# A four-block image network on eight cores: depthwise taps folded into TensorE products, shifted planes written from one product, and one row copy and eight fillers moved into the attention

## The chip, the cores and the metric

The kernel runs on one Trainium2 chip as eight copies, one per core, each on one image of 128 channels by 32 by 32 pixels. The cores do not talk to each other. The metric is the device time, in microseconds (us), of the slowest core. On each core the matrix engine (TensorE, PE in the rows; its weight loads are PEld), VectorE (DVE), ScalarE (ACT), GpSimd (POOL) and the DMA queues of SyncE (SP) run their own instruction streams and meet only at semaphores.

## The reference

Four blocks follow each other on `x` of shape (8, 128, 32, 32):

```
L0: linear attention (q, k, v, normed), 1x1, then two 3x3 convolutions: x = h * x + x
L1: three dilated depthwise+pointwise convs give Fp1, Fp2, Fp3 (16 channels)
    M = softmax(Fp2^T Fp3, axis=-1)          # 1024 x 1024
    x = x + conv1x1(Fp1 M^T)
L2: y = norm of x over all of (C, H, W), * gn_w + gn_b, mean over 2x2 -> 16 x 16
    y, gate = split(w_in y); y = silu(depthwise3x3(y))
    rows, cols = bidirectional scans of y; y = 0.5*(rows + cols)*sigmoid(gate)
    x = x + bilinear upsample(w_out y)
L3: h = relu(bn(w1 x))                        # 32 channels
    off = conv3x3(h, woff) + boff             # 18 offsets and 9 masks per pixel
    h = sum over 9 taps of w2 * mask * bilinear(h, pixel + offset)
    out = relu(bn(w3 relu(bn(h))) + x)
```

## The kernel before, in words

The order on every engine is written out by hand; `S["name"]` is a semaphore that one engine raises and another waits for. An instruction at the head of an engine's stream that waits holds back all that stands behind it there.

**Attention of L1.** `scores(t)` makes 128 rows of the 1024 x 1024 score matrix (two products of 512 columns) and `maximum(t)` on VectorE reduces them to a row maximum, 1.2 us each, eight in all. The 1024 queries are then done in two halves, g = 0 and 1. `maxrow(g)` turns four negated maxima into a row of `f2`; ScalarE copies the high part (L654) and VectorE the low part (`low_row`, L864). Only then `transposed(g, j)` runs eight times: a product of transposed scores, whose exponential ScalarE takes (L659), two PSUM banks deep. `values(g, half)` (L444) multiplies four exponentials with `f1T`. In the first half the last four `scores` and `maximum` are still under way between these steps. `running(b, n)` (L464) issues n products whose result nobody reads; the text calls them fillers. The first half has none.

**L2.** After the second half, VectorE takes statistics of `x2` (L887, L891), two tiny products with `mean` spread them over the partitions, and a chain of one-column instructions ends in `y0` (L909), the normed and pooled image, 128 x 256. TensorE multiplies it by `winY` and `winG`; ScalarE copies the first into the padded `ypad`, once straight and once transposed for the column scan; VectorE makes the depthwise convolution in nine steps over `ypad` (L915, and L918 eight times). Then a sigmoid and a product give `y2`, products with `wd` and `wv` (L516, L517) and the sigmoid `dl` (L685) feed the two scans (L929, L930), and `wout` (L522) the upsampling `x3` (L952).

**L3.** `w1T` is `w1` four times side by side, so one product gives the 32 channels four times. It is applied to `x2` early and to `x3` late, and added up in PSUM. Each of the four copies is then written, normed and rectified, to `S4` at its own shift (0 or 1 rows, 0 or 1 columns): five writes on ScalarE (L701) and three pairs on VectorE (L963, L971), each on 32 partitions.

```
S4[s, y:y + HR, 1 - dx:W + 1 - dx]   # group grp: dy, dx = divmod(grp, 2)
```

From `S4` come the offsets (`offsets(h)`, L533; four products on 32 output partitions each), turned by `offset_columns(h)` (L541) to pixels on partitions; VectorE makes the gather indices `ix` from them in ten steps (L981 to L999). Nine transposes of `S4` (L553) give the table of 2x2 neighbourhoods, which is copied to `quads` and stored to DRAM by one DMA (L232). GpSimd waits for that DMA and for `ix`, and then issues 72 gathers, nine taps by eight blocks of 128 pixels (L283).

```
for h in range(2): for each block t, tap k: indirect DMA table -> G[:, k, t, :]
parts = ... (((0, 4), (4, 8)) if k < TAPS - 1 else ((0, 4), (4, 6), (6, 8)))
```

VectorE weighs, sums and transposes each part as it lands (L1018, L1021, L1024), TensorE multiplies each tap by its weights, and a short tail writes the output.

Of the kernel before, what the change touches and what calls it, by code (L numbers as in the profile page):

```python
# [8 lines left out]
ALU = mybir.AluOpType  # L9
# [5 lines left out]
N = H * W  # L15
# [23 lines left out]
        ("coT", C), ("den", 1), ("winY", C), ("winG", C), ("dwk", 9), ("wd", C), ("wv", C), ("wout", C),  # L39
        ("w1T", C), ("woff", 4 * 32), ("w2K", TAPS * CB), ("w3T", C), ("base", T * 18), ("sum4", CB),  # L40
# [16 lines left out]
def build(nc, x, first, rest, convs, table, out):  # L57
    with ExitStack() as ctx:
# [80 lines left out]
        p2, y0, y1, y2, es, gate, dl, bb, sf, sr, ss, yg = (temp(NP) for _ in range(12))  # L139
# [4 lines left out]
        gs = sb("gs", [128, 8])  # L144
        ypad = sb("ypad", [128, h2 + 2, w2 + 2])
# [9 lines left out]
        offT = sb("offT", [128, T, 27])  # L155
# [12 lines left out]
        wq = bank(3)[:, 0:T * 36].rearrange("p (t k g) -> p t k g", t=T, k=9)  # L168
        G = sb("G", [128, TAPS, T, 128])
        w2d = sb("w2d", [128, TAPS, 128])  # L170
# [12 lines left out]

        S = {}
        for n in ("x_in wa_in wt_in c_in zeroed wh wl xh xl kvt_ps kvt_sb ksq krn kn q_ps qh ql qsq qss_ps norm "
                  "kv_ps kv_sb ks_ps ksr_sb agg_ps den rden dcol_ps rrow_ps scol_ps z_sb m2_ps rvr_sb m2_sb u_ps num mul ah al c1_ps hh hl "
                  "c2_ps x1 x1h x1l consts bias_ps bnv bnr krt gn_rt tap_ps Ya Yv f_ps fh fl f1T_ps f1T_sb s_ps mx "
                  "nmh nml nmrow_ps nmrow nmlow st_ps e pv_ps U z_ps rec zr x2 stats pooled stat gn_ps dev gnv gn "
                  "y0 yw_ps ypad gate y1 es y2 dv_ps dl scan_in scan yg z2_ps zp up rs res w1_ps s4a s4t s4v "
                  "tab_ps quads_a quads_v table_in off4_ps off4 offT_ps w2d "  # L190
                  "offT ixs wt1 em wq ix corner gw sm flip conv_ps h3 w3_ps o ob stored").split():
            S[n] = ctx.enter_context(nc.semaphore("s_" + n))
        parts = [(k, a, b) for k in range(TAPS) for a, b in (((0, 4), (4, 8)) if k < TAPS - 1 else ((0, 4), (4, 6), (6, 8)))]
# [24 lines left out]
        ACT_SHIFTS = (2, 3)  # L218
# [7 lines left out]
        def _(sp):  # L226
            sp.dma_start(xin[:], x).then_inc(S["x_in"], 16)
            sp.dma_start(cstage[0], convs[:, 0:9 * C]).then_inc(S["c_in"], 16)

            sp.wait_ge(S["quads_a"], 2)  # L230
            sp.wait_ge(S["quads_v"], 1)
            sp.dma_start(table.rearrange("(t p) c -> p t c", p=QP), quads).then_inc(S["table_in"], 16)  # L232
# [5 lines left out]
        def _(pool):  # L238
# [10 lines left out]
            g.memset(nm[:].bitcast(F32), 0.0).then_inc(S["zeroed"], 1)  # L249
            g.memset(mean[:], 1.0 / C).then_inc(S["zeroed"], 1)  # L250
            for buf in (ypad, af, ab, S4):
                g.memset(buf[:], 0.0).then_inc(S["zeroed"], 1)


# [8 lines left out]
            g.memset(w2d[:], 0.0).then_inc(S["w2d"], 1)  # L263
# [14 lines left out]
            pool.wait_ge(S["table_in"], 16)  # L278
            for n, (k, a, b) in enumerate(parts):
                if k == 0:  # L280
                    pool.wait_ge(S["ix"], a // HT + 1)
# [5 lines left out]
        def _(pe):  # L287
# [178 lines left out]
            for t in range(HT + 1):  # L466
                if t >= 2:
                    running(5, 2)
                scores(t)
# [676 lines left out]
```

## Time and profile before

| | us |
|---|---|
| median of 3 runs (lowest, highest) | 246.88 (244.54, 247.55) |
| the profiled execution, its own time | 246.05 |
| span of its slowest core, core 0 | 244.2 |
| spans of the other cores | 238.4 to 242.5 |

The profiled execution lies 1.85 us above the span of its slowest core and 0.83 us under the median. All times in the rows count from the start of a core's span. A filler shows as busy TensorE, so TensorE's busy share says little here. The granted clock is a share of 2.4 GHz: 1.00 is 2.4 GHz and 0.50 is 1.2 GHz. A product in 4-byte floats shows as two records.

### The profile page before, as it was taken

To read this page: it belongs to the slowest core of one execution; us is meant where nothing else is said; L and a number is where in the kernel's file an instruction comes from. 1 tells how busy PE (TensorE), PEld (TensorE's weight loads), DVE (VectorE), ACT (ScalarE), POOL (GpSimd) and SP (SyncE) were. 2 spreads that over 40 slices of the span, in tenths; PEclk is the share of its full clock that TensorE was granted. 3 is DMA by queue.
4 is the path that set the end of the run, shared out by engine and by line. 5 is a ranking of instruction groups with operands and counts; after the bars stand their busy time and mean duration, and the time that the engine had idled before them with its cause. 6 is when DMAs were issued, how large, how long until landed. Compare 5 with 4: busy or idle time off the path is not lost.

```text
span 240.6 us, 1648 instructions; the slowest of 8 cores (238.4 to 244.2 us)
## 1 busy us (share of the span) xinstructions
PE 130.3 (54%) x541; PEld 83.9 (35%) x541; DVE 112.3 (47%) x238; ACT 55.1 (23%) x112; POOL 82.1 (34%) x100
## 2 busy tenths in 40 slices
PE   0499879999999899987977710102012021020230
PEld 0597757777653534555654410000000000000010
DVE  0574590132587941073759573335433453345432
ACT  2485130201657345534014410000000000000002
POOL 9100000000000000035004047777777777777700
PEclk9999979999999957997799975555555555555555
DMA  6910000000000000000000032211111211111102
GB/s 193 283 64 0 3 1 0 0 3 1 0 0 0 0 0 3 0 0 0 0 3 0 30 80 55 56 55 55 55 55 55 55 55 55 55 55 55 55 11 87
DMA packets 4488, 9.18 MB, mean 38 GB/s; under 512 B 1280, under 2 KB 2432, under 8 KB 4352
## 3 DMA queue, kind: packets, MB, share of 16 engines
q0 software_dynamic: 2304, 4.72, 6.8%
q10 hardware_dynamic: 576, 2.39, 3.1%
q1 hardware_dynamic: 1600, 1.97, 3.1%
q8 instruction: 4, 0.07, 0.1%
q14 instruction: 4, 0.03, 0.1%
HBM read 7.96 MB, written 1.11 MB: 38 GB/s over the span
## 4 chain that ended last, share of the span: by engine, by line
PE 40%; DVE 22%; issue 18%; POOL 9%; DMA 5%; ACT 4%; DVEq 0%; SPq 0%
PE psum L365 12%; POOL G L283 9%; DVE kvt L1021 6%; PE psum L293 4%; DVE G L1018 4%; PE psum L392 4%; DMA wa<-in_first 3%; PE psum L436 2%; DVE mx L852 2%; PE psum L444 2%; PE psum L403 2%; DMA quad_table<-work 2%; PE psum L299 2%; DVE E L1024 1%; PE psum L464 1%
## 5 line engine op out<-in xcount | busy, mean ns | idle before, releaser
L283 POOL DMA_INDIRECT G<-quad_table,ix x72 | 68.1, 946 | 29.3 <-issue 19.2
L564 PE MATMUL psum<-E,w2d 128*128 128x256 f32 x16 | 9.7, 712 | 74.6 <-issue 74.6
L1018 DVE TENSOR_TENSOR G<-G,psum 128x512 f32<-128x512 f32 (+1 forms) x19 | 12.5, 660 | 50.4 <-DMA G<-quad_table,ix 50.4
L259 POOL TENSOR_TENSOR work<-x 128x256 f32<-128x256 f32 x2 | 1.4, 716 | 99.3 <-DVE x L885 99.3
L564 PEld LDWEIGHTS psum<-E,w2d 128*128 128x128 f32 x16 | 4.0, 312 | 79.7 <-issue 79.7
L365 PE MATMUL psum<-attn,c 128*128 128x512 f32 x108 | 28.3, 426 | 3.1 <-ACT c L619 2.7
L365 PEld LDWEIGHTS psum<-attn,c 128*128 128x128 f32 x108 | 21.5, 200 | 9.4 <-issue 3.4
L718 ACT ACTIVATE kvt<-psum,bnb,bns 128x256 f32<-128x256 f32 x1 | 0.6, 565 | 92.6 <-PE psum L564 92.6
L464 PE MATMUL psum<-xs,identr 128*128 128x512 f32 x60 | 18.6, 432 | 0.6 <-DVE work L929 0.6
L1021 DVE TENSOR_REDUCE kvt<-G 128x128 f32<-128x512 f32 (+1 forms) x19 | 18.5, 973 | 0.6
L464 PEld LDWEIGHTS psum<-xs,identr 128*128 128x128 f32 x60 | 11.5, 196 | 4.6 <-DVE work L929 1.0
L852 DVE TENSOR_REDUCE mx<-psum 128x1 f32<-128x1024 f32 x8 | 9.5, 1220 | 2.1 <-PE psum L415 2.1
L293 PE MATMUL psum<-wkvq,xs 128*128 128x256 f32 x24 | 5.5, 421 | 9.0 <-DVE xs L731 9.0
L392 PE MATMUL psum<-x1p,wf 128*96 128x512 f32 x36 | 9.1, 411 | 0.0
L436 PE MATMUL psum<-f 96*128 96x512 f32 x16 | 7.9, 554 | 1.2 <-DVE f L864 0.9
L275 POOL TENSOR_TENSOR res<-x 128x512 f32<-128x512 f32 x2 | 2.6, 1292 | 17.1 <-DVE x L952 17.1
L293 PEld LDWEIGHTS psum<-wkvq,xs 128*128 128x128 f32 x24 | 5.2, 328 | 9.0 <-DVE wkvq L731 9.0
L840 DVE COPY Y<-psum 32x512 f32<-32x512 f32 (+3 forms) x9 | 5.9, 654 | 2.3 <-PE psum L392 2.0
L392 PEld LDWEIGHTS psum<-x1p,wf 128*96 128x96 f32 x36 | 5.9, 164 | 3.0
L803 DVE SCALAR_TENSOR_TENSOR attn<-psum,wt,attn 128x512 fp32r<-128x512 f32 x2 | 1.4, 749 | 11.5 <-ACT attn L626 11.5
L436 PEld LDWEIGHTS psum<-f 96*128 96x128 f32 x16 | 3.7, 246 | 8.0 <-issue 3.3
L415 PE MATMUL psum<-f 96*128 96x512 f32 x16 | 6.1, 479 | 0.5 <-DVE mx L852 0.5
(218 smaller groups left out, 225.1 us busy)
## 6 DMA issues: line engine op xcount, KB each, us to landing
G<-quad_table,ix POOLq DMA_INDIRECT x72
wt<-in_rest ACTq DMA_DIRECT2D x1, 1120.0 KB, 12.6
G<-in_convs SPq DMA_DIRECT2D x1, 576.0 KB, 11.7
G<-in_convs ACTq DMA_DIRECT2D x1, 576.0 KB, 13.5
quad_table<-work SPq DMA_DIRECT2D x1, 576.0 KB, 4.3
xin<-in_x SPq DMA_DIRECT2D x1, 512.0 KB, 5.9
wa<-in_first ACTq DMA_DIRECT2D x1, 385.0 KB, 6.3
out_x<-res SPq DMA_DIRECT2D x1, 256.0 KB
```

What stands on the lines that cost most here:

```text
L283: pool.indirect_dma_start(G[:, k, t, :], None, table, bass.IndirectOffsetOnAxis(ap=ix[:, TAPS * t + k:TAPS * t + k + 1], axis=0)).then_inc ...
L293: m = mm(out, lhsT(i), rhs(j), start=start and n == 0, stop=stop and n == 2)
L365: m = mm(bank(banks[h]), cw[:, i, tap * C:(tap + 1) * C], attn[:, j, dy + HR * h:dy + HR * h + HR, dx:dx + W], start=n == 0, stop=n == 26)
L392: m = mm(bank(3 * h + n)[0:96, :], wf[:, i, dx].rearrange("p y r -> p (y r)"), x1p[:, part, image_rows(h), c0:c0 + W], start=dx == 0 and p ...
L415: m = mm(bank(b + h), f2[:, 128 * t:128 * (t + 1)], half_of(f3, h), start=True, stop=True)
L436: mm(softmax_bank(9 * g + 1 + j), f3[:, 128 * j:128 * (j + 1)], half_of(f2, g), start=True, stop=True)\
L464: mm(bank(b), identr[:], half_of(xs[:, 0, :], 0), start=True, stop=True)
L564: mm(bank(2)[:, 0:T * CB], w2d[:, k, :], flipped[k], start=k == 0, stop=k == TAPS - 1).then_inc(S["conv_ps"], 1)
L840: v.tensor_copy(Y[s, i, to, :], image(bank(3 * h + n)[s, :], W)[:, fr, :]).then_inc(S["Yv"], 1)
L852: v.tensor_reduce(mx[:, t:t + 1], bank(b, 2), AX_X, ALU.max).then_inc(S["mx"], 1)
L1018: v.tensor_tensor(four, four, wq[:, a:b, k, :].unsqueeze(3).to_broadcast([128, b - a, 4, CB]), ALU.mult).then_inc(S["gw"], 1)
L1021: v.tensor_reduce(part.rearrange("p (t c) -> p t c", c=CB), four.rearrange("p t g c -> p t c g"), AX_X, ALU.add)\
```

## The change

**Attention.** The low row of the first half is copied right after the maxima that it needs, ahead of the fifth maximum; eight fillers are put into the first half. On VectorE, at the first half's start, before:

```order
L852 TENSOR_REDUCE mx<-psum 128x1 x4
L857 TENSOR_SCALAR nm<-mx 128x4
L859 SCALAR_TENSOR_TENSOR nm<-mx,nm 128x4
L852 TENSOR_REDUCE mx<-psum 128x1
L864 CAST f<-psum 1x512
L852 TENSOR_REDUCE mx<-psum 128x1 x3
```

and now, where `mx` are the maxima, `nm` their negatives and `f` the queries with the copied row:

```order
L921 TENSOR_REDUCE mx<-psum 128x1 x4
L926 TENSOR_SCALAR nm<-mx 128x4
L928 SCALAR_TENSOR_TENSOR nm<-mx,nm 128x4
L933 CAST f<-psum 1x512
L921 TENSOR_REDUCE mx<-psum 128x1 x4
```

The copy has moved ahead of one maximum. On TensorE, from `maxrow(0)` (the rows on `identr,nm`) to the first half's last `transposed`, before:

```order
L425 MATMUL psum<-identr,nm 65x128 x4
L415 MATMUL psum<-f 128x512 x2
L436 MATMUL psum<-f 128x512 x2
L415 MATMUL psum<-f 128x512 x2
L436 MATMUL psum<-f 128x512 x2
L415 MATMUL psum<-f 128x512 x2
L436 MATMUL psum<-f 128x512 x2
L444 MATMUL psum<-E,f1T 32x512 x4
L436 MATMUL psum<-f 128x512 x2
```

and now, its first twelve rows (L451 is `scores`, L472 `transposed`, L500 the filler):

```order
L461 MATMUL psum<-identr,nm 65x128 x4
L451 MATMUL psum<-f 128x512 x2
L500 MATMUL psum<-xs,identr 128x512 x3
L472 MATMUL psum<-f 128x512
L500 MATMUL psum<-xs,identr 128x512
L472 MATMUL psum<-f 128x512
L451 MATMUL psum<-f 128x512 x2
L472 MATMUL psum<-f 128x512
L500 MATMUL psum<-xs,identr 128x512
L472 MATMUL psum<-f 128x512
L451 MATMUL psum<-f 128x512 x2
L472 MATMUL psum<-f 128x512
```

Three fillers stand ahead of the first `transposed`, and one behind the first, third, fifth, seventh and eighth.

**Folded taps.** `wy` holds, per tap, `winY` times that tap's depthwise weight (two GpSimd products at the start of the kernel), so that nine accumulated TensorE products over the padded `y0p` make projection and depthwise convolution at once. `ypad`, its two copies and the nine VectorE steps go. The transposed half is made by reading `y2` transposed in the `wd` and `wv` products, which become four products on 64 x 64 blocks. The norm is computed around a pivot, the mean of the first half image, so that one product of two columns spreads both moments.

**Shifted planes.** `w1` is scaled by the norm's factor and transposed on chip in the attention (one transpose, one tiny product, two ScalarE copies). `plane` gives each of the four copies its own shifted place in PSUM; `biases` fills it with the bias inside the image and nought at its border, `squeezed` adds the product of `x2` early and of `x3` late. Rows come in three chunks, and one rectifying write per chunk on all 128 partitions makes `S4`. On TensorE, from the product of the statistics (L566) to the products with `wv` (`y0p` is the padded image, `G` holds `wy`):

```order
L566 MATMUL psum<-mv,mean 128x1
L515 MATMUL psum<-inside,b1row 32x510 x4
L521 MATMUL psum<-x,w1f 32x14x32 x2
L521 MATMUL psum<-x,w1f 32x15x32 x2
L500 MATMUL psum<-xs,identr 128x512 x2
L572 MATMUL psum<-gs,mean 128x2
L500 MATMUL psum<-xs,identr 128x512 x6
L577 MATMUL psum<-y0p,G 128x256 x9
L579 MATMUL psum<-y0p,wt 128x256
L500 MATMUL psum<-xs,identr 128x512 x3
L584 MATMUL psum<-work,wt 64x256
```

where before stood:

```order
L501 MATMUL psum<-mv,mean 128x1
L503 MATMUL psum<-gs,mean 128x1
L464 MATMUL psum<-xs,identr 128x512 x4
L507 MATMUL psum<-work,wt 128x256
L508 MATMUL psum<-work,wt 128x256
L511 MATMUL psum<-x,wt 128x512 x2
L464 MATMUL psum<-xs,identr 128x512 x12
L516 MATMUL psum<-work,wt 128x256
```

The nine products and the bias and plane products have come in; the fillers are fewer and stand elsewhere.

**Table, indices, end.** The table is stored by three DMAs as its pieces are ready, the eight fillers ahead of the offsets go, the copy of the turned offsets and one rounding step go from the index chain, and the last tap's last part is one block instead of two. The core of the diff:

```
+            def plane(c, g, inner):
+                dy, dx = divmod(g, 2)
+                r0, r1 = CHUNKS[c]            # ((0, 15), (15, 25), (25, 34))
...
+            def biases(c):
+                for g in range(4):
+                    out, ones_in = plane(c, g, False)
+                    mm(out, b1row[0:1, 32 * g:32 * g + 32], ones_in, start=True, stop=False)
+            def squeezed(c, img, stop):
+                for g in range(4):
+                    out, rows = plane(c, g, True)
+                    m = mm(out, w1f[:, 32 * g:32 * g + 32], img[:, rows, :], start=False, stop=stop)
...
+                if t == 2:
+                    pe.wait_ge(S["w1s"], 1)
+                    nc.tensor.transpose(bank(0)[:, 0:128], w1s[:], w("ident")).then_inc(S["w1c_ps"], 1)
...
+            pe.wait_ge(S["w1c"], 2)
             maxrow(0)
...
             scores(HT + 1)
+            running(4, 3)
             for j in range(T):
                 transposed(0, j)
+                if j not in (1, 3, 5):
+                    running(4, 1)
...
             pe.wait_ge(S["y0"], 1)
+            for tap in range(TAPS):
+                m = mm(y1, wy[:, tap, :], y0p[:, tap // 3:tap // 3 + h2, tap % 3:tap % 3 + w2], start=tap == 0, stop=tap == TAPS - 1)
...
+            pe.wait_ge(S["x2"], 2)
+            for c in (1, 2):
+                biases(c)
+                squeezed(c, x2, False)
+            running(4, 6)
             pe.wait_ge(S["yg"], 2)
             mm(bank(0)[:, 0:NP], w("wout"), yg, start=True, stop=True).then_inc(S["z2_ps"], 1)
+            running(4, 8)
+            for c in range(3):
+                pe.wait_ge(S["rs"], 4 if c else 2)
+                squeezed(c, x3, True).then_inc(S["w1_ps"], 1)
...
-            running(3, 8)
-            pe.wait_ge(S["s4a"], 5)
-            pe.wait_ge(S["s4v"], 3)
+            pe.wait_ge(S["s4a"], 1)
+            quad_tiles(0)
+            pe.wait_ge(S["s4v"], 1)
             offsets(0)
+            pe.wait_ge(S["s4a"], 2)
+            quad_tiles(1)
+            quad_tiles(2)
...
 ScalarE
+            for c in (0, 2):
+                act.wait_ge(S["w1_ps"], c + 1)
+                r0, r1 = CHUNKS[c]
+                a_(S4f[:, QS * r0:QS * r1], bank(1 + c)[:, 0:(r1 - r0) * QS], ACT.Relu).then_inc(S["s4a"], 1)
...
 VectorE
             negated(0)
-            maximum(HT)
             low_row(0)
-            for t in range(HT + 1, T):
+            for t in range(HT, T):
                 maximum(t)
```

The constants `wt` grow by 503 columns (`winY` loses 64, the nine repeated tap weights add 567), 251 KB.

## Rows read from the trace of the kernel before

**Rows 1.** Groups by line, core 0: count, busy us, mean ns, idle before.

```profile
L283 POOL DMA_INDIRECT G<-quad_table,ix x72 | 68.1, 946 | 30.8 <-issue 21.6 <-DMA quad_table<-work 9.2
```

**Rows 2.** Stretches of core 0: busy us by engine; `PEclk` third from last.

```profile
84.00:85.00 1.00, 0.08 (x1) 0.11 (x2) 0.94 (x3) 0.06 (x1) 0.00 (x0) 1.00 0.00 0
...
94.00:96.00 2.00, 2.00 (x11) 0.92 (x4) 0.00 (x0) 0.27 (x1) 0.00 (x0) 0.53 0.00 0
...
113.00:114.00 1.00, 0.06 (x1) 0.06 (x1) 0.85 (x3) 0.82 (x2) 0.68 (x2) 0.50 0.00 0
```

**Rows 3.** Timeline of core 0, attention's halves: start, us, instruction.

```profile
83.47 0.59 ACT L654 ACTIVATE f<-psum 1x512 fp32r<-1x512 f32 x1 [0.26 <-PE psum L425]
...
84.08 0.69 DVE L864 CAST f<-psum 1x512 fp32r<-1x512 f32 x1
...
89.00 1.94 PE L444 MATMUL psum<-E,f1T 128*32 128x512 f32 x8
...
93.14 0.59 ACT L654 ACTIVATE f<-psum 1x512 fp32r<-1x512 f32 x1 [0.36 <-PE psum L425]
...
96.70 1.79 ACT L659 ACTIVATE E<-psum 128x512 f32<-128x512 f32 x3
...
98.98 1.06 PE L444 MATMUL psum<-E,f1T 128*32 128x512 f32 x8
...
106.33 0.60 ACT L668 ACTIVATE kvt<-psum 128x512 f32<-128x512 f32 x1 [2.21 <-PE psum L455]
```

**Rows 4.** Timeline of core 1, the same two instructions of its second half.

```profile
90.63 0.59 ACT L654 ACTIVATE f<-psum 1x512 fp32r<-1x512 f32 x1
...
102.70 0.60 ACT L668 ACTIVATE kvt<-psum 128x512 f32<-128x512 f32 x1 [2.21 <-PE psum L455]
```

**Rows 5.** A stretch of core 1, columns as in rows 2.

```profile
90.00:96.00 6.00, 5.58 (x31) 2.39 (x31) 0.69 (x1) 4.81 (x10) 0.00 (x0) 1.00 0.01 3
```

**Rows 6.** Timeline of core 0, from the normed image to the scan's output product.

```profile
113.36 0.53 DVE L909 TENSOR_SCALAR work<-work,gs 128x256 f32<-128x256 f32 x1
...
122.28 0.59 PE L516 MATMUL psum<-work,wt 128*128 128x256 f32 x2
...
122.91 0.47 ACT L685 ACTIVATE work<-psum,wt 128x256 f32<-128x256 f32 x1 [1.86 <-PE psum L516]
...
127.17 0.70 PE L522 MATMUL psum<-work,wt 128*128 128x256 f32 x2 [0.90 <-DVE work L937]
...
127.52 2.22 PE L464 MATMUL psum<-xs,identr 128*128 128x512 f32 x8
```

**Rows 7.** Timeline of core 0, from the shifted planes to the first gather.

```profile
131.65 4.03 ACT L701 ACTIVATE S<-psum,bnb,bns 32x512 f32<-32x512 f32 x5 [3.19 <-PE psum L528]
...
132.15 1.13 PE L528 MATMUL psum<-x,wt 128*128 128x512 f32 x2 [0.61 <-DVE x L952]
...
136.04 1.07 PE L533 MATMUL psum<-S,wt 128*32 128x512 f32 x8 [0.91 <-DVE S L971]
...
138.94 0.39 SPq L232 DMA_DIRECT2D quad_table<-work  x1
...
140.91 0.24 DVE L999 TENSOR_SCALAR ix<-ixf,wt 128x36 uint32<-128x36 f32 x1
...
142.65 1.13 POOL L283 DMA_INDIRECT G<-quad_table,ix  x1 [9.21 <-DMA quad_table<-work]
```

**Rows 8.** Timeline of core 0, weighing late gathered parts, 512 and 256 elements.

```profile
229.11 0.69 DVE L1018 TENSOR_TENSOR G<-G,psum 128x512 f32<-128x512 f32 x1 [2.78 <-DMA G<-quad_table,ix]
...
234.16 0.42 DVE L1018 TENSOR_TENSOR G<-G,psum 128x256 f32<-128x256 f32 x1 [1.26 <-DMA G<-quad_table,ix]
```

**Rows 9.** DMA issues of core 0: KB, us from issue to landing.

```profile
wt<-in_rest ACTq DMA_DIRECT2D x1, 1120.0 KB, 13.5
...
out_x<-res SPq DMA_DIRECT2D x1, 256.0 KB, 2.5
```

**Rows 10.** Timeline of core 0, first reader of `wt` on TensorE.

```profile
27.40 3.61 PE L299 MATMUL psum<-wt,rcol 128*128 128x128 f32 x16
```

More of the change, by code:

```diff
@@ L228, in _ @@
             sp.dma_start(cstage[0], convs[:, 0:9 * C]).then_inc(S["c_in"], 16)
[L230 to L232 removed]
+            tiles = table.rearrange("(t p) c -> p t c", p=QP)
+            for n, (a, b) in enumerate(PIECES):
+                if n == 1:
+                    sp.wait_ge(S["quads_v"], 1)
+                else:
+                    sp.wait_ge(S["quads_a"], n // 2 + 1)
+                sp.dma_start(tiles[:, a:b, :], quads[:, a:b, :]).then_inc(S["table_in"], 16)
             sp.wait_ge(S["ob"], 4)
@@ L507, in _ @@
-            mm(bank(4)[:, 0:NP], w("winY"), y0, start=True, stop=True).then_inc(S["yw_ps"], 1)
-            mm(bank(5)[:, 0:NP], w("winG"), y0, start=True, stop=True).then_inc(S["yw_ps"], 1)
-            for h in range(2):
-                mm(bank(1 + h), w("w1T"), half_of(x2[:].rearrange("p a b -> p (a b)"), h), start=True, stop=False)
-            for tap in range(TAPS - 1):
-                pe.wait_ge(S["y1"], tap + 1)
-                running(3, 2 - tap % 2)
-            pe.wait_ge(S["y2"], 1)
@@ L516, in _ @@
-            mm(bank(6)[:, 0:NP], w("wd"), y2, start=True, stop=True).then_inc(S["dv_ps"], 1)
-            mm(bank(7)[:, 0:NP], w("wv"), y2, start=True, stop=True).then_inc(S["dv_ps"], 1)
-            running(3, 5)
-            pe.wait_ge(S["scan"], 1)
-            running(3, 4)
+            mm(bank(0)[:, 0:1], mean[:], mv0[:, 0:1], start=True, stop=True).then_inc(S["pivot_ps"], 1)
+            biases(0)
+            pe.wait_ge(S["x2"], 1)
+            squeezed(0, x2, False)
+            running(5, 2)
@@ new lines, in _ @@
+            running(6, 3)
+            pe.wait_ge(S["y2"], 1)
+            rows, cols = slice(0, INNER), slice(INNER, 128)
+            for b, name in ((6, "wd"), (7, "wv")):
+                mm(bank(b)[rows, 0:NP], w(name)[rows, rows], y2[rows], start=True, stop=True)
+                mm(bank(b)[cols, 0:NP], w(name)[cols, cols], image(y2[cols], w2).rearrange("p a b -> p b a"),
+                   start=True, stop=True).then_inc(S["dv_ps"], 1)
+            pe.wait_ge(S["x2"], 2)
+            for c in (1, 2):
+                biases(c)
+                squeezed(c, x2, False)
@@ L530, in offsets, with quad_tiles @@
+            def quad_tiles(n):
+                for t in range(*PIECES[n]):
+                    m = nc.tensor.transpose(bank(5 + n)[0:QP, (t - PIECES[n][0]) * 128:(t - PIECES[n][0] + 1) * 128],
+                                            S4f[:, QP * t:QP * (t + 1)], w("ident"))
+                m.then_inc(S["tab_ps"], 1)
             def offsets(h):
@@ L717, in _ @@
+            for h in range(2):
+                act.wait_ge(S["ixs"], 7 * h + 1)
+                a_(em[:, HT * h:HT * h + HT, :], turned(h)[:, :, 18:27], ACT.Sigmoid).then_inc(S["em"], 1)
+            act.wait_ge(S["consts"], 19)
             act.wait_ge(S["conv_ps"], TAPS)
```

242 lines of the change are left out of this document (118 added, 124 removed).

## Prediction

> **What bounds the kernel now.** I read the list of cores first: core 0 ends last, 1.7 us behind the next, and the profiled execution takes 246.05 us against its span of 244.2. So its trace carries the sum. Then the groups by line: 72 gathers keep GpSimd 68.1 us busy with 21.6 us of issue between them, 89.7 us in a row [rows 1]. They are untouched, all they depend on comes ahead of them, and every microsecond by which the first gather starts earlier is a microsecond of the span. The first starts at 142.65 [rows 7]. The chain of waits before it runs through three places that the change touches: the attention, the norm with its depthwise steps, and the way from the shifted planes to the table.
>
> The stretches show what the attention's first half suffers from. TensorE is busy for 0.08 of the microsecond from 84, while VectorE runs a maximum and the low row; the granted clock then falls, and is still 0.53 on average from 94 to 96 [rows 2]. The price is on the rows: the same `values` product takes 1.94 us in that half and 1.06 in the second [rows 3]. Halving the clock doubles what scales with it, so 512 columns cost 0.88 at full clock and 1.76 at half, with 0.18 fixed; 256 columns cost 0.44. A second fall comes at 113, where TensorE is idle again [rows 2], but there VectorE's nine steps are the chain.
>
> **The attention.** The first half goes from one row copy on ScalarE to the next, 83.47 to 93.14: 9.67 us [rows 3]. The low row started at 84.08, behind a maximum; now it starts with ScalarE's copy at about 83.47 and ends near 84.15. The last `scores` ahead of it still ends near 84.0, and three fillers of at most 0.28 (eight took 2.22 [rows 6]) bring the first `transposed` to about 84.7. With no such gap left, and a filler per step, I expect the clock to hold. Then ScalarE sets the pace: eight exponentials at 0.60 (three in 1.79 [rows 3]), 4.8, half a microsecond into them, another half for `values` between them. The next row product needs seven of the eight, so the next copy starts near 90.75: 2.4 saved. Nothing saved and 3.2 (no `values` in the way) are the ends. The four maxima now queued behind the low row start 1.3 late, but four of them end by 89, a microsecond before they are asked for; `scores` in between wait for them 0.2 at worst.
>
> The second half gains too. Core 0 takes 13.19 from copy to `z`'s last copy, 93.14 to 106.33 [rows 3]; core 1, whose clock stood at 1.00 by then [rows 5], takes 12.07 [rows 4]. That is 1.1, on core 0; the other cores' lack of it leaves core 0 last all the same. Together **-3.5**.
>
> **The norm and the taps.** From the start of `y0` to the sigmoid `dl` are 113.36 to 122.91, 9.55 us [rows 6]. What goes: a projection at half clock, two copies and nine VectorE steps in a row. What comes: `y0` 0.58, nine products of 256 columns at 0.44, 3.96 and 0.18, a sigmoid and a product from PSUM at 0.47 each, and from the `wd` product to its reader 0.63 (122.28 to 122.91). That is 6.3, 6.4 with hand-overs: 3.15 saved. The pivot takes one product's round trip of about 0.6 off the norm and puts two small steps in: 0.4 saved, between 0 and 0.8. TensorE must be there in time: ahead of the spread of the moments stand a bias and a plane product of four pieces each, which as four column groups take about 1.0 together (four of 512 took 1.07 [rows 7]), so 2.0 and two fillers from about 108.4, done by 111 when the moments are. Six fillers then reach to 112.8, and `y0` is done near 113.5.
>
> Behind `dl` nothing changes for 4.26 us up to `wout` (127.17 [rows 6]). But TensorE now does the `wd` and `wv` products (0.9), four groups of 340, 320, 306 and 256 columns (2.1, and up to 0.7 fixed) and six fillers (1.5): counted from `y2`, that ends 0.3 later than the scan. So `wout` is 3.15 + 0.4 - 0.3 = **-3.25**.
>
> The four 64 x 64 products run as two pairs in my sum: the nearest row has four products on different output partitions of one bank at once [rows 7].
>
> The Trainium skill speaks against that (TensorEngine Tiling (Array Packing), Restrictions and Gotchas): row tiles cannot access the same PSUM bank at once, and each pair here is two row tiles in one bank. No row of this trace shows such a pair.
>
> **From the planes to the first gather.** From the first of ScalarE's five writes to the first gather are 131.65 to 142.65, 11.0 [rows 7]. The five took 4.03; they become one write per chunk. The second half of `x3` comes at 132.15 [rows 7], half a microsecond behind that first write, and sets the new chain: chunk 1 0.73 on TensorE, a write of 340 columns 0.5, chunk 2 and three transposes in between, offsets from about 133.75. From the offsets to `ix` took 136.04 to 141.15 [rows 7], 5.1; the copy and the rounding step that go are about 0.3 and 0.25, so `ix` is ready at 138.3. The table is later. Its six other tiles are transposed behind the offsets, copied by 136.3, and the last two DMAs go at 136.35 and 136.75. The whole store took 3.7 from issue to gather [rows 7], one of 256 KB 2.5 to land [rows 9]; the second piece lands at 138.85, and the third, half its size, half a microsecond on. I take 139.4 for the first gather, with 138.9 and 140.45 (the full 3.7 for the last piece) as ends: **-3.25**. The fillers that go here leave TensorE idle for no longer than about 0.7.
>
> **The end.** The last part is 128 elements per partition instead of 256. Weighing takes 0.69 at 512 and 0.42 at 256 [rows 8], so 0.13 less at 128, in three such steps: **-0.4**. One more part costs nothing: it fits between two gathers.
>
> **At nothing.** `wt` grows from 1120 to 1371 KB; at its own rate that adds 3.0 to 13.5 [rows 9], landing near 18, and TensorE first reads it in earnest at 27.4 [rows 10]; if its cover went, it would cost what exceeds that. `wy` is some 3 us on GpSimd, idle until the pooling. Scaling and turning `w1` falls into TensorE's and ScalarE's idle time during the first maxima; uncovered it is about 1.
>
> **The sum.** 3.5 + 3.25 + 3.25 + 0.4 = 10.4; 246.05 - 10.4 = 235.65, so **235.6**. The profiled execution lies 0.8 under the median, inside the 3 us over which three runs spread, so I leave it there.
>
> **Rivals.** In the order of their prices. *The pairs run one after another.* `dl` comes 0.44 later, TensorE's queue 0.9, and `wout` follows TensorE: 236.5. For it: rows of the array shared by two products into one bank are in no row; against it: different output partitions did run together. Chance 0.15. This is where the skill's tiling page would land.
>
> *The taps run at half clock.* TensorE waits for `y0` as it did at 113. Nine products then take 7.9: 235.6 + 4 = 239.6. Against it: bias and plane products fill 108 to 111, where before only fillers to 110 stood. Chance 0.11.
>
> *The first half stays at half clock.* Then 3.5 is lost, and eight fillers stand in a half where TensorE is the bound: 0.25 each at full clock (2.22 less 0.18, by eight [rows 6]), so 0.5 at half, 4.0 less the 0.6 of the earlier low row. 235.6 + 3.5 + 3.4 = 242.5. For it: the fall followed a stretch with little work, and waits on exponentials remain. Against it: the second half, with a filler per step, ran at 1.00. Chance 0.10.
>
> *The pieces of the planes do not run side by side* (the slower side). Their weights are 32 wide like the offsets', but the bias has one input row, and the outputs lie at shifted places. One after another, chunk 0 early costs 6.7 instead of 1.9, the other two 8.4 instead of 2.8, and the late ones some 4.5 more: 4.5 behind the slack, 5.6 and 4.5 are 14.6, so 250.2. It decides when more than 10.4 of that is real, about seven tenths. Against it: two kinds of 32-wide products ran four at once [rows 3, 7]. Chance 0.04.
>
> That leaves 0.60 for 235.6.
>
> **How the numbers follow.** The range starts at the sum with its good ends (0.8 more in the attention, 0.4 in the norm, 0.5 at the table, and 1.1 for a run without core 0's late start): 232.8. Upward it takes in the pairs and the taps at half clock together (0.9 and 4.0): 240.6. The other two cases, 0.14, lie outside. Two per cent, 4.9 us, is about what a measurement of this kernel can tell from no change, so faster means under 241.9: the first three cases and a little of the fourth, 0.88; within, 0.10; slower, part of the last, 0.02.
>
> **What would show it.** Right: `values` near 1.06 in both halves and a clock of 1.00 through the first; about 7.3 from copy to copy; nine taps in about 4; the plane groups near 1.0 each; the gather about 8 behind the first relu write instead of 11. Wrong: a clock of 0.50 after `y0` or in the first half, TensorE late for `wout` by more than 0.3, pieces of the planes in a row, or GpSimd waiting for the table far behind `ix`.

## The result, and the profile after

The changed kernel takes 240.56 us by the median of four runs (239.67 to 240.98), the kernel before 247.22 in four runs beside it: a ratio of 0.975, with an interval of 0.971 to 0.979. That is 6.7 us faster. 235.6 was forecast, 10.4 less than the profiled execution before. In some executions the cores of one die run at a lower clock than the others; ratios and intervals leave such executions out, medians don't.

Inside the profiled execution nearly all of the forecast seems to be there. From the list of cores, span and mean granted clock of the slowest:

```profile
core 4: 234.7 us, clock 0.782
```

That is 9.5 us under core 0 of before. But this execution took 240.49 us, 5.8 above its slowest span, where the one before lay 1.85 above; the other three have slowest spans of 237.3 to 238.6. So neither profiled execution stands for its kernel, and the first experiment asks how far each is off.

The steps first, all on core 4. The attention's two halves, ScalarE's row copies and last copy and TensorE's `values`, which answer to [rows 3]:

```profile
83.42 0.59 ACT L730 ACTIVATE f<-psum 1x512 fp32r<-1x512 f32 x1 [0.29 <-PE psum L461]
...
87.98 1.07 PE L480 MATMUL psum<-E,f1T 128*32 128x512 f32 x8
...
90.72 0.59 ACT L730 ACTIVATE f<-psum 1x512 fp32r<-1x512 f32 x1
...
95.42 1.07 PE L480 MATMUL psum<-E,f1T 128*32 128x512 f32 x8
...
102.78 0.60 ACT L744 ACTIVATE kvt<-psum 128x512 f32<-128x512 f32 x1 [2.21 <-PE psum L491]
```

7.30 and 12.06 us, `values` 1.07 in both. The stretches of the first half, busy time by engine and `PEclk` third from last (compare [rows 2]):

```profile
83.00:85.00 2.00, 2.00 (x12) 1.62 (x12) 1.55 (x2) 0.83 (x3) 0.00 (x0) 1.00 0.00 0
85.00:87.00 2.00, 1.89 (x9) 1.19 (x7) 2.00 (x3) 1.56 (x4) 0.00 (x0) 1.00 0.00 0
```

The clock holds at 1.00. From the normed image to the output projection, answering to [rows 6]:

```profile
109.36 0.51 DVE L984 TENSOR_SCALAR y0p<-work,gs 128x256 f32<-128x256 f32 x1
...
109.92 4.15 PE L577 MATMUL psum<-y0p,G 128*128 128x256 f32 x18 [0.52 <-DVE y0p L984]
...
115.14 0.62 PE L585 MATMUL psum<-work,wt 64*64 64x256 f32 x1
...
116.02 1.04 PE L585 MATMUL psum<-work,wt 64*64 64x256 f32 x2
...
116.24 0.47 ACT L757 ACTIVATE work<-psum,wt 128x256 f32<-128x256 f32 x1 [1.31 <-PE psum L585]
...
119.86 0.60 DVE L1004 TENSOR_TENSOR work<-work 64x256 f32<-64x256 f32 x1
...
121.07 0.59 PE L593 MATMUL psum<-work,wt 128*128 128x256 f32 x2
```

The nine taps take 4.15. The sigmoid `dl` begins 6.88 behind `y0`, not 6.4; 1.10 behind the first of the 64 x 64 products (L585 is the column half), not 0.63; and these end at 117.06, 1.92 behind their start. The projection begins 0.6 behind the end of its input (119.86 + 0.60). From the planes to the first gather, answering to [rows 7]:

```profile
125.25 0.60 ACT L768 ACTIVATE S<-psum 128x510 f32<-128x510 f32 x1 [3.00 <-PE psum L521]
...
127.51 1.07 PE L610 MATMUL psum<-S,wt 128*32 128x512 f32 x8
...
128.14 2.71 SPq L258 DMA_DIRECT2D quad_table<-work  x3
...
132.02 0.24 DVE L1049 TENSOR_SCALAR ix<-ixf,wt 128x36 uint32<-128x36 f32 x1
...
133.50 1.15 POOL L319 DMA_INDIRECT G<-quad_table,ix  x1 [6.25 <-DMA quad_table<-work]
```

8.25 instead of 7.75. The gather waits for the table, not for its indices `ix`, as the run table_two_queues shows below. And one thing shows that the forecast had at nothing: the two products for `wy` on GpSimd, and VectorE beside them.

```profile
15.36 3.23 POOL L287 TENSOR_TENSOR G<-wt 128x576 f32<-128x576 f32 x2 [7.26 <-DMA wt<-in_rest]
...
16.25 1.08 DVE L813 TENSOR_TENSOR kvt<-kvt,krn 128x512 f32<-128x512 f32 x1
...
17.45 1.70 DVE L813 TENSOR_TENSOR kvt<-kvt,krn 128x512 f32<-128x512 f32 x1
```

### The profile page after: what moved, and what is told of

It is laid out like the page before. It is cut to its first block, busy times and chain, and to the rows that moved or that the text cites. A ratio compares the mean times of both kernels' runs of the same rounds, so it can differ in the third digit from the quotient of the medians.

```text
span 234.6 us, 1783 instructions; the slowest of 8 cores (229.1 to 234.7 us)
## 1 busy us (share of the span) xinstructions
PE 128.3 (55%) x612; PEld 81.7 (35%) x612; DVE 107.2 (46%) x228; ACT 51.9 (22%) x109; POOL 86.4 (37%) x104
## 3 DMA queue, kind: packets, MB, share of 16 engines
HBM read 8.22 MB, written 1.11 MB: 40 GB/s over the span
## 4 chain that ended last, share of the span: by engine, by line
PE 47%; issue 34%; DVE 11%; ACT 3%; DMA 3%; DVEq 0%; ACTq 0%
PE psum L401 12%; PE psum L637 5%; PE psum L428 4%; PE psum L329 3%; DMA wa<-in_first 3%; PE psum L500 3%; PE psum L439 2%; PE psum L335 2%; PE psum L451 2%; PE psum L577 2%; PE psum L480 2%; PE psum L472 2%; DVE x L1019 1%; DVE kvt L813 1%; PE psum L521 1%
## 5 line engine op out<-in xcount | busy, mean ns | idle before, releaser
L637 PE MATMUL psum<-E,Y 128*128 128x256 f32 x16 | 9.7, 712 | 73.1 <-issue 73.1
L1068 DVE TENSOR_TENSOR G<-G,psum 128x512 f32<-128x512 f32 (+2 forms) x20 | 12.7, 635 | 48.5 <-DMA G<-quad_table,ix 44.6
L637 PEld LDWEIGHTS psum<-E,Y 128*128 128x128 f32 x16 | 4.0, 310 | 78.2 <-issue 78.2
L1071 DVE TENSOR_REDUCE kvt<-G 128x128 f32<-128x512 f32 (+2 forms) x20 | 18.6, 932 | 0.7
L500 PE MATMUL psum<-xs,identr 128*128 128x512 f32 x44 | 15.5, 449 | 0.0
L500 PEld LDWEIGHTS psum<-xs,identr 128*128 128x128 f32 x44 | 8.9, 208 | 3.0 <-issue 1.4
L472 PE MATMUL psum<-f 96*128 96x512 f32 x16 | 6.8, 437 | 0.2 <-ACT E L735 0.2
L287 POOL TENSOR_TENSOR G<-wt 128x576 f32<-128x576 f32 x2 | 3.2, 1635 | 7.8 <-DMA wt<-in_rest 7.8
L713 ACT ACTIVATE Y<-psum 32x512 f32<-32x512 f32 (+3 forms) x9 | 5.0, 561 | 3.0 <-PE psum L428 2.9
```

The source lines that it names most:

```text
L472: mm(softmax_bank(9 * g + 1 + j), f3[:, 128 * j:128 * (j + 1)], half_of(f2, g), start=True, stop=True)\
L500: mm(bank(b), identr[:], half_of(xs[:, 0, :], 0), start=True, stop=True)
L637: mm(bank(2)[:, 0:T * CB], w2d[:, k, :], flipped[k], start=k == 0, stop=k == TAPS - 1).then_inc(S["conv_ps"], 1)
L713: a_(Y[s, i, to, :], image(bank(3 * h + n)[s, :], W)[:, fr, :], ACT.Copy).then_inc(S["Ya"], 1)
L1068: v.tensor_tensor(four, four, wq[:, a:b, k, :].unsqueeze(3).to_broadcast([128, b - a, 4, CB]), ALU.mult).then_inc(S["gw"], 1)
L1071: v.tensor_reduce(part.rearrange("p (t c) -> p t c", c=CB), four.rearrange("p t g c -> p t c g"), AX_X, ALU.add)\
```

## The experiments

Four kernels ran together on one chip in each of three sessions, in three rounds each. Ratios are to the kernel before in the same session (medians 246.41, 245.03 and 246.18). The mean of a kernel's eight spans, averaged over its runs, is steadier than the slowest span and stands beside.

| kernel | session | median us | ratio (interval) | mean span us |
|---|---|---|---|---|
| before_again | 1 | 246.34 | 0.999 (0.995 to 1.003) | 240.2 |
| wy_late | 1 | 238.50 | 0.969 (0.961 to 0.977) | 232.7 |
| pairs_apart | 1 | 240.09 | 0.976 (0.968 to 0.983) | 233.8 |
| attn_undone | 1 | 243.58 | 0.983 (0.971 to 0.995) | 236.8 |
| mixed | 2 | 239.43 | 0.979 (0.973 to 0.985) | 233.4 |
| cols_straight | 2 | 237.28 | 0.970 (0.965 to 0.974) | 231.4 |
| table_two_queues | 2 | 238.76 | 0.978 (0.972 to 0.984) | 233.1 |
| y2_split | 2 | 237.10 | 0.970 (0.964 to 0.976) | 231.6 |
| after_again | 3 | 239.74 | 0.976 (0.966 to 0.985) | 233.5 |
| low_row_only | 3 | 241.13 | 0.985 (0.975 to 0.994) | 235.3 |
| fillers_only | 3 | 239.29 | 0.976 (0.968 to 0.984) | 233.8 |
| joined | 3 | 236.01 | 0.963 (0.955 to 0.971) | 230.5 |

**before_again and after_again.** Both kernels unchanged.

> The kernel before, unchanged, to have the span of every core for several of its executions. In the profiled executions the slowest span fell from 244.2 to 234.7 us, 9.5, close to the forecast, but the medians fell by 6.7 only. Theory A (the profiled execution of the changed kernel had a short span by luck: its other executions have slowest spans of 237.3 to 238.6): here the slowest spans lie at 244 to 246 and the time is some 2 us above them in every run, so that spans differ by about as much as times. Theory B (the change lengthens what lies outside the slowest span, the cores' starts or the landing of the larger weights): here time minus slowest span stays at 1.85 or less, against 1.8 to 5.8 in the changed kernel.

> The changed kernel, unchanged, beside the next three on one chip, for the spans of its cores in more executions. Theory A (time minus slowest span is as large as before's, 3.0 us on average over ten executions of it, and the mean of the eight spans falls by as much as the time, 6 to 7 us, from 240.2): a mean of spans of 233 to 234 and a time some 3 us above the slowest. Theory B (the changed kernel's cores start or end further apart): time minus slowest span of 4 us or more on average.

Before: in ten executions the time lies 1.8 to 5.5 above the slowest span, 3.1 on average; changed kernel: 1.8 to 5.8 in eight, 2.9 on average. So theory B falls in both: on average nothing moved outside the spans. The mean span of before is 239.1 to 240.9 in those ten and 241.0 in the profiled execution from which the forecast was made, above all ten (of 27 further executions beside the experiments two are longer, 241.4 and 242.0); the changed kernel's first profile, 232.0, is the shortest of its eight. The averages, 240.2 and 233.5, differ by 6.6, as the times do. So the core of theory A holds: the two profiled executions lay towards opposite ends of their kernels' spreads. Its numbers don't: the slowest spans of before lie at 241.4 to 244.5, not at 244 to 246, and the time isn't steadily 2 us above them. Core 0 of before in the new execution:

```profile
80.83 0.59 ACT L654 ACTIVATE f<-psum 1x512 fp32r<-1x512 f32 x1 [0.26 <-PE psum L425]
...
89.05 0.59 ACT L654 ACTIVATE f<-psum 1x512 fp32r<-1x512 f32 x1
...
101.11 0.60 ACT L668 ACTIVATE kvt<-psum 128x512 f32<-128x512 f32 x1 [2.21 <-PE psum L455]
```

Its first half takes 8.22 where [rows 3] have 9.67, its second 12.06 where they have 13.19. The stretches of that half say why:

```profile
84.00:86.00 2.00, 2.00 (x6) 1.34 (x5) 1.52 (x2) 1.09 (x2) 0.00 (x0) 0.50 0.00 0
86.00:88.00 2.00, 2.00 (x11) 0.46 (x10) 1.18 (x3) 1.24 (x3) 0.00 (x0) 0.95 0.00 0
```

The clock falls to 0.50 here too, but is back near 87. Five of the eight cores take 8.2, three 9.7 to 9.8. In the first profile all eight took 9.6 to 9.8.

**wy_late.** The folding of the taps waits until VectorE is idle.

```diff
             pool.wait_ge(S["wt_in"], 16)
+            pool.wait_ge(S["consts"], 19)
             dwr = w("dwr").rearrange("p (k o) -> p k o", k=TAPS)
```

> The changed kernel, but the two products that fold the taps wait on GpSimd until the constants are done, near 38 us, where VectorE is idle. Theory A (they hold up VectorE: its two k products took 1.08 and 1.70 us on core 4 instead of 0.69 and 0.69): both are 0.69 again, from the first square to the norm takes 10.4 us on average instead of 10.97 and the time falls by 0.6 to 1.4 us, to about 239.5. Theory B (VectorE is slowed by something else there, the landing of the larger weights): the products stay above 1 us, and the time stays within 0.3 us of 240.6.

The same two products on VectorE, core 4 (its lines are one further down):

```profile
13.72 0.69 DVE L814 TENSOR_TENSOR kvt<-kvt,krn 128x512 f32<-128x512 f32 x1
...
15.04 0.69 DVE L814 TENSOR_TENSOR kvt<-kvt,krn 128x512 f32<-128x512 f32 x1
```

Both are 0.69 again. From ScalarE's first square to the first `norm` takes 10.17 on average over the cores, 10.17 to 10.30 in all six kernels with the late folding, 10.97 to 11.95 in the six without it, and 10.27 to 10.38 before: about 1.2 us, up to 2.1 on single cores. The time is 1.6 less than pairs_apart's, which is the changed kernel in all but a rearrangement that costs 0.15 to 0.33 us in its stages, and 2.1 less than the changed kernel's on record. Theory A holds. By the Trainium skill (SBUF — State Buffer, Who interferes with whom), a VectorE instruction with two inputs from SBUF and a GpSimd one that reads SBUF share a read port, and the later waits. These rows agree; that the wait lasts for the whole other instruction, they don't show by themselves.

**pairs_apart and cols_straight.** The four 64 x 64 products, in an order that keeps neighbours out of one bank; then, on top of wy_late, with a column operand that isn't turned (cols_straight leaves the turn out, so it is good for its times alone). The edits in short form:

```diff
-  (6 wd rows) (6 wd cols) (7 wv rows) (7 wv cols)
+  (6 wd rows) (7 wv cols) (6 wd cols) (7 wv rows)      # pairs_apart
-  image(y2[cols], w2).rearrange("p a b -> p b a")
+  y2[cols]                                             # cols_straight
```

> The changed kernel, but the four 64 x 64 products alternate between two PSUM banks, so that neighbours which use different rows of the array never write to the same bank. In the changed kernel they ran one after another, 1.92 us from the first start to the last end, and the sigmoid began 1.10 us behind the first start. Theory A (two row tiles do not run at once into one bank, but do into two): the four end 1.0 to 1.1 us behind the first start, TensorE reaches the projection 0.5 us or more earlier, the time falls by 0.5 us on cores whose TensorE is late there. Theory B (64-row products do not overlap at all in this form): 1.9 us again, no change of the time. The sigmoid keeps its 1.10 us by either.

> The kernel wy_late, where the products of the column half read y2 in the order in which it lies instead of turned, so that the column path is computed over the wrong direction; all else is the same. The last pair's kernel showed that its first theory does not hold: with the order row d, column v, column d, row v the sigmoid came 1.96 us behind the first start, which is twice a column product and nothing else, while the row products stood inside that time. Theory A (a 64-row product that reads its 256 columns with a step of 16 elements takes 0.96 us, a straight one 0.44, and two row tiles do run side by side even in one bank): the four end 0.9 to 1.0 us behind the first start, the sigmoid comes at 0.6 to 0.65 instead of 1.10, dl is 0.45 earlier and the projection about 0.5 earlier by a TensorE that is not late. Theory B (row tiles run one after another at 0.44 each): 1.9 and 1.10 again.

pairs_apart, core 0 (L584 and L587 rows, L585 and L586 columns; start and duration of TensorE's records, then the sigmoid):

```profile
114.65 0.43 PE L584 MATMUL psum<-work,wt 64*64 64x256 f32 x1
114.66 0.62 PE L585 MATMUL psum<-work,wt 64*64 64x256 f32 x1
...
115.13 0.59 PE L587 MATMUL psum<-work,wt 64*64 64x256 f32 x2
115.53 1.03 PE L586 MATMUL psum<-work,wt 64*64 64x256 f32 x2
...
116.61 0.47 ACT L758 ACTIVATE work<-psum,wt 128x256 f32<-128x256 f32 x1 [2.16 <-PE psum L586]
```

The sigmoid comes 1.96 behind the first start instead of 1.10, and the four again take 1.9. Neither theory said that. L587 starts before L586, though it stands behind it in the stream, and the row products lie within the time of the column products: rows and columns do run side by side, and two column products alone take 1.9. In cols_straight, core 4 (L585 rows, L586 columns):

```profile
113.68 0.43 PE L585 MATMUL psum<-work,wt 64*64 64x256 f32 x1
113.68 0.43 PE L586 MATMUL psum<-work,wt 64*64 64x256 f32 x1
...
114.38 0.38 PE L585 MATMUL psum<-work,wt 64*64 64x256 f32 x1
114.38 0.38 PE L586 MATMUL psum<-work,wt 64*64 64x256 f32 x1
...
114.37 0.47 ACT L758 ACTIVATE work<-psum,wt 128x256 f32<-128x256 f32 x1 [0.91 <-PE psum L586]
```

Row and column records start together, into one bank; the four end 1.1 behind the first start, and the sigmoid comes at 0.69. Read with a step of 16 elements, a column product takes 0.96; read straight, about 0.5. By the Trainium skill (TensorEngine Tiling (Array Packing), Restrictions and Gotchas), different row tiles cannot access one PSUM bank at once. These rows differ: both row tiles wrote bank 6, on different partitions, from 113.68 on, and alternating the banks brought nothing (1.9 and 1.9). The slow turned read agrees with what the Trainium skill (SBUF — State Buffer, Door 1) says of SBUF's lines of 16 bytes, that an access which goes to a new line each time pays for it.

**y2_split.** The same gain with the turn kept: VectorE writes `y2` in two halves, the second turned (in short form).

```diff
-            v.tensor_tensor(y2, y1, es, ALU.mult)
+            v.tensor_tensor(y2[0:INNER], y1[0:INNER], es[0:INNER], ALU.mult)
+            v.tensor_tensor(image(y2[INNER:128], w2), <y1[INNER:128] turned>, <es[INNER:128] turned>, ALU.mult)
```

> The kernel wy_late, with y2 written in two halves by VectorE, the column half turned on the way, so that all four 64-row products read straight; the result stays the same. If a turned operand costs 0.96 instead of 0.44 per product (theory A), the second half's 0.43 on VectorE takes back what the sigmoid gains, dl stays within 0.15 us, and TensorE is 0.5 us earlier at the projection: the next stage takes 5.0 instead of 5.47, the time is 0.3 to 0.6 us less. If the pairs run one after another whatever they read (theory B), dl comes 0.4 later and the time is 0.4 more.

The second write takes 0.58 on VectorE. From the norm's square root to `dl` 7.91 instead of 7.86, from `dl` to the projection's reader 5.14 on every core, where wy_late has 5.47 on four and 7.0 on four. The time is 1.7 under table_two_queues of the same session (wy_late but for the queue of one DMA). Theory A holds; the gain is larger than expected because the 7.0 is gone as well, which the next run was to explain.

**mixed.** The six fillers ahead of the projection dealt out among the plane products (on wy_late).

```diff
             for c in (1, 2):
                 biases(c)
+                running(4, 1)
                 squeezed(c, x2, False)
-            running(4, 6)
+                running(4, 1)
+            running(4, 2)
```

> The kernel wy_late, with the six fillers ahead of the output projection dealt out between the four groups of bias and plane products instead of behind them; no instruction more or less. In wy_late the clock fell to 0.50 on cores 0, 3, 6 and 7 at the end of these groups, while TensorE was busy all the time, and from dl to the next marker took 7.0 us there, 5.47 on the others. Theory A (a stretch of 2.6 us of products that use 32 columns of the array, and the bias one row, lets the clock fall; whole-array products between them hold it): 5.47 on all cores, the time 0.5 to 1.5 us under wy_late, near 237.5. Theory B (the fall comes of something ahead of the groups, or is left to chance): 7.0 on some cores again and no change of the time.

Theory A falls: the stage takes 7.6 to 8.2 on six of eight cores and 6.05 on the other two. Stretches of core 4 of this kernel:

```profile
115.00:117.00 2.00, 2.00 (x19) 0.50 (x17) 1.74 (x5) 0.20 (x1) 0.00 (x0) 1.00 0.00 0
117.00:119.00 2.00, 2.00 (x18) 0.63 (x10) 1.83 (x4) 0.00 (x0) 0.00 (x0) 0.76 0.00 0
119.00:121.00 2.00, 2.00 (x11) 0.78 (x11) 0.00 (x0) 0.00 (x0) 0.00 (x0) 0.50 0.00 0
```

and of core 4 of cols_straight:

```profile
115.00:117.00 2.00, 2.00 (x32) 0.47 (x24) 1.97 (x5) 0.00 (x0) 0.00 (x0) 1.00 0.00 0
117.00:119.00 2.00, 2.00 (x16) 1.36 (x9) 1.51 (x4) 0.00 (x0) 0.00 (x0) 1.00 0.00 0
```

TensorE's records leave no gap in either, and its clock falls from 2.4 to 1.2 GHz in the first. With the turned operand ahead this happened on 27 of 72 cores in nine profiles, with a straight one on 0 of 24 in three. So the turned products have a part in it, and small products alone don't do it; why one core falls and its neighbour doesn't stays open.

**table_two_queues.** The third piece of the table goes out from ScalarE (on wy_late; in short form).

```diff
+            act.wait_ge(S["quads_a"], 2)
+            act.dma_start(tiles[:, 7:9, :], quads[:, 7:9, :]).then_inc(S["table_in"], 16)   # no longer SP's third
```

> The kernel wy_late, with the third piece of the table issued by ScalarE right behind its copy instead of by SP as the third in a row. In the changed kernel the first gather stood at 133.50 on core 4, 1.24 behind the end of its indices, waiting for the table; SP's three issues took 2.71 us together. Theory A (SP's issues stand one behind another and the last is what the gather waits for): from the last plane's write to the first gather 0.6 to 1.1 us less than 8.3, the time by as much. Theory B (the landing of 256 KB sets it, whichever queue it is in): less than 0.3.

Core 4 of it, issues, indices and first gather:

```profile
126.41 0.44 ACTq L778 DMA_DIRECT2D quad_table<-work  x1
126.50 0.37 SPq L258 DMA_DIRECT2D quad_table<-work  x1
...
128.60 0.24 DVE L1053 TENSOR_SCALAR ix<-ixf,wt 128x36 uint32<-128x36 f32 x1
...
130.06 1.15 POOL L320 DMA_INDIRECT G<-quad_table,ix  x1 [6.24 <-DMA quad_table<-work]
```

and its pieces, KB and us from issue to landing:

```profile
quad_table<-work SPq DMA_DIRECT2D x1, 256.0 KB, 2.7
quad_table<-work SPq DMA_DIRECT2D x1, 192.0 KB, 2.1
quad_table<-work ACTq DMA_DIRECT2D x1, 128.0 KB, 2.1
```

From the first plane write to the gather 8.32 on average, 8.45 in wy_late and 8.33 in the changed kernel: theory A falls, theory B holds. The third piece now lands at 128.5, ahead of the end of `ix` (128.84). But the second, 256 KB in SP's queue, goes out at 126.50 and lands at 129.2, 0.38 behind `ix`; in the changed kernel the last landing, of SP's third issue at 130.34, came 0.40 behind it. So the edit hardly moved the last landing, and that sets the gather: it starts 0.83 behind the last landing on every core of the twelve profiles of the changed kernel and its variants, whether the landing comes 0.38 or 1.14 behind `ix`. In before it starts 0.28 behind the landing on all sixteen cores of two profiles. There GpSimd waits for the table first and then for `ix`, in the changed kernel the other way round; whether the 0.55 come of that, no run shows.

**attn_undone, low_row_only, fillers_only.** The changed kernel without both of the attention's edits, with the earlier low row alone, and with the fillers alone.

```diff
+            maximum(HT)                        # attn_undone, fillers_only: the low row behind it
             low_row(0)
-            running(4, 3)                      # attn_undone, low_row_only: no fillers,
-                if j not in (1, 3, 5):         # neither these three
-                    running(4, 1)              # nor one in five of the steps
```

> The changed kernel with the attention's edits alone undone: the low row stands behind the fifth maximum again, and the first half's fillers are gone. Theory A (these edits gave what the trace shows, 9.67 to 7.30 us from copy to copy, and kept the clock up afterwards): 9.7 us again, a clock near 0.5 at the end of the first half, and a time 2.4 to 3.0 us above the changed kernel's, near 243. Theory B (the clock would hold without them, as other work ahead has moved): under 1 us more.

> The changed kernel without its eight fillers in the attention's first half; the low row stays ahead of the fifth maximum. Undoing both edits gave 9.65 us from copy to copy on seven of eight cores, 8.21 on one, against 7.30, and a time of 243.6. Theory A (the fillers hold the clock, the low row alone saves the 0.6 by which it starts earlier): near 9 us on most cores, a granted clock of 0.5 in the half, the time 2 us above the changed kernel's. Theory B (the gap behind the low row was what let the clock fall, and without it the clock holds by itself): 7.3 to 7.5 us on all cores, the time within 0.4 us of the changed kernel's.

> The changed kernel with the low row behind the fifth maximum again; its fillers stay. By theory A of the run before (fillers hold the clock): 7.9 us from copy to copy, 0.6 more than 7.30 for the later low row, a clock of 1.00, the time 0.6 us above the changed kernel's. By its theory B (the gap ahead of the low row lets the clock fall): 9 us or more, as the fillers then run at half clock, the time 2 us or more above.

Without both, the first half takes 9.65 to 9.72 on seven cores and 8.21 on one, the second 12.91 on average: 3.0 more than the changed kernel in the two together, and as much in the mean span (236.8 against 233.8 in pairs_apart). Theory A holds there. With the low row alone, 9.5 to 9.6 on five cores, 8.31 on one, and 7.30 on two (cores 5 and 7); its second half takes 12.06 on all eight. So theory A holds on six cores, theory B on two. Core 4 of low_row_only, the first half:

```profile
81.00:83.00 2.00, 1.52 (x6) 0.50 (x4) 1.83 (x3) 1.11 (x3) 0.00 (x0) 0.83 0.00 0
83.00:85.00 2.00, 1.86 (x4) 1.50 (x5) 1.82 (x3) 0.74 (x3) 0.00 (x0) 0.50 0.00 0
```

With the fillers alone 7.42 to 7.44 on all eight, with a time no longer than the changed kernel's (239.29 and 239.74). Of the 3.0 us in the two halves the fillers alone take 2.9 and the low row alone 1.5, so the two overlap. Beside the fillers the earlier low row is worth 0.13, not 0.6: in the changed kernel the next row copy (90.72) stands right behind the eighth exponential, which ends at 90.60. That the low row alone held the clock on two cores speaks for its gap as a part of the cause, but not enough of it.

**joined.** wy_late, y2_split, one filler less ahead of the projection, and nine fillers ahead of the first convolution.

```diff
                 columns_spread(bank(6 + h), h).then_inc(S["rrow_ps"], 1)
+            for _ in range(9):
+                mm(bank(0), wkvq[:, 0, 0:C], half_of(xs[:, 0, :], 0), start=True, stop=True)
```

> The changed kernel with what the runs point to: the folding of the taps late, y2 written in two halves so that every 64-row product reads straight, one filler less ahead of the output projection, and nine fillers on TensorE while it waits for the first convolution's input, near 31 us, where the clock fell on most cores (from the first attention write to the first convolution's end 16.2 us on the cores on which it held, 17.6 to 19.2 on the others). Expected by adding: 1.6 for the folding and 1.6 for the straight operand, each as it stood against a kernel on the same chip, and 1.0 to 1.7 for the convolution, against the changed kernel: 236 to 236.5 where that has 240.5. If the clock falls there for another reason than the idle stretch, the nine fillers give nothing and the time is near 237.3.

236.01, 3.7 under the changed kernel in the same session, where adding gave 4.0 to 4.5; the ratio to it is 236.01 / 239.74 = 0.984, and none of its four times reaches the lowest of the changed kernel's four (236.59 and 238.10). The changed kernel, core 4, ahead of the first convolution:

```profile
32.00:34.00 2.00, 0.05 (x1) 0.08 (x1) 2.00 (x4) 1.92 (x3) 0.00 (x0) 0.86 0.00 0
34.00:36.00 2.00, 2.00 (x5) 1.62 (x6) 2.00 (x5) 0.05 (x1) 0.00 (x0) 0.50 0.01 4
```

and joined:

```profile
34.00:36.00 2.00, 2.00 (x10) 1.55 (x9) 1.87 (x9) 0.17 (x1) 0.00 (x0) 1.00 0.00 0
```

The stage takes 16.14 to 16.24 on all eight cores, 17.5 on average in after_again. This stage is no part of the change.

## Why the prediction was wrong

Where the forecast's 10.4 went, by stages, as means of the eight cores; the last two columns are the two pairs of profiled executions, those of the result and those of before_again and after_again:

| stage | forecast | first pair | second pair |
|---|---|---|---|
| up to the first row copy | 0 | 81.47 to 81.47: 0.0 | 81.60 to 82.69: +1.1 |
| attention, two halves | -3.5 | 22.16 to 19.35: -2.8 | 20.98 to 19.35: -1.6 |
| norm and taps, to `dl` | -3.55 | 16.63 to 13.47: -3.2 | 16.17 to 13.47: -2.7 |
| `dl` to the projection's reader | +0.3 | 5.00 to 5.85: +0.85 | 5.00 to 5.67: +0.7 |
| upsampling, to the first plane write | 0 | -0.2 | -0.2 |
| planes to first gather | -3.25 | 11.65 to 8.33: -3.3 | 11.24 to 8.36: -2.9 |
| end | -0.4 | -0.4 | -0.3 |
| sum | -10.4 | -9.0 | -6.0 |

The times show 6.7, between the two sums and nearer to the second. The median, 240.56, falls just inside the stated range (232.8 to 240.6), and that is luck: its upper end stood for the pairs one after another and the taps at half clock, and most of what is missing was lost elsewhere. The steps that failed:

**The attention at core 0's price.** This term was mis-sized: -3.5 is exactly what core 0 shows (22.86 to 19.35), but "its trace carries the sum" took one core of one execution as the kernel's state. The 1.1 of the second half stood on three of the eight cores; the 2.4 of the first stood on all eight of that execution, but on five of eight in the next only 0.9 was to be had. The term is worth 1.6 and 2.8 in the two pairs, and 3.0 when it is undone (attn_undone). Its mechanism held: `values` 1.07 twice, a clock of 1.00, 7.3 from copy to copy. The low row's 0.6 was wrong: beside the fillers it is worth 0.13.

The norm and taps were priced in the same way. In the first profile of before `y0` to `dl` takes 9.5 to 9.7 on all cores, in the second 8.4 to 8.9 on five of eight, as the half clock there ends sooner: on average 0.45 less to be saved.

**`wy` "at nothing".** The named cover, an idle GpSimd, was there; the step failed in that it asked who else was busy on GpSimd and not whom GpSimd would hold up. VectorE's two products for the keys went from 0.69 each to 1.08 and 1.70, and 1.2 us, more on single cores, stands on the path. In the first pair it is in part hidden by a first convolution that happened to keep its clock on four cores of the changed kernel (16.2 against 17.6).

**The pairs.** The step took 0.63 from the `wd` product to its reader. It is 1.10, not because the pairs run one after another, as the rival had it, but because the column operand is turned. The rival's size for `dl`, 0.44, was close, with the wrong cause; so was its 0.9 for the queue: TensorE reaches the projection 0.5 late at full clock, and 2.0 late on the cores where the clock then falls. The forecast had 0.3.

**The gather.** "The table is later" held: on core 4 of the changed kernel `ix` is ready 7.0 behind the first plane write (6.65 was forecast) and the table's last piece lands at 7.4 (some 7.7 was). What failed is the hand-over: the step let the gather start with that landing, and it starts 0.83 later. Core 0 got 2.74 of its 3.25.

The taps (4.15 for 4.14), the plane groups (side by side, 1.0 for the largest), the larger `wt` (ScalarE's first copy of loaded data starts at 7.1 to 7.7 us on average in the changed kernel and its variants, 7.3 to 7.4 before) and the end came as forecast. The rivals of half clock in the taps and in the first half didn't come in any of the changed kernel's profiles.

## What to carry to other kernels

One profile is one execution: before pricing a clock that has fallen, look at how many cores show it, take a second execution, and price the gain at their mean. Work put on an idle engine can hold up a busy one: here 3 us on GpSimd cost VectorE 1.2. A turned operand is cheaper turned where it is written: here 0.58 us more on VectorE brought two TensorE products from 0.96 to about 0.5 each. When a transfer is moved to another queue, look which piece lands last.

## What the runs showed of the hardware that was not expected

- A 64-row product of 256 columns in 4-byte floats takes 0.96 us when its operand is read with a step of 16 elements, and about 0.5 straight.
- Two 64-row tiles ran side by side into one PSUM bank on different partitions: four products in 1.1 us.
- TensorE's clock fell from 1.00 to 0.50 while its records fill every stretch (27 of 72 cores, none of 24 with no turned operand ahead).
- A GpSimd product of two operands stretched a VectorE one from 0.69 to 1.70.
- The first gather began 0.83 us behind the landing of the table's last piece on all 96 cores of the changed kernel and its variants, and 0.28 behind it on all 16 of before.
